# A graph layer on one core: TensorE's order by pairs of blocks, one more step of lag, and VectorE scaling 1 block of 24

## The chip, the cores and the metric

The kernel runs on one core of a Trainium2 chip. The metric is the device time in microseconds (us). Before the change it is 610.74 us, the median of three runs (609.01 to 611.61).

## The reference

100,000 nodes with 128 features, 25,000 edges sorted by destination, all in fp32.

```
h   = maximum(layernorm(x), 0)
msg = relu(h[src] + edge_attr)
agg = segment_sum(msg, dst, num_segments=100000)
h   = (1 + eps) * h + agg
out = x + relu(h @ W1 + b1) @ W2 + b2
```

## The kernel before

The nodes are worked in 196 blocks of 512 (four tiles of 128 nodes, `TILES = 4`). Messages are made in groups of 512 edges, stored to the tensor `msgs` in memory, and read back in windows for a pair of blocks (`v_t`). Each engine has a program of its own, a list of steps; step c of an engine does each stage for the block that lies that stage's lag behind c. 24 steps (`U`) stand in a loop body; the start and the end are written out. Nothing schedules at run time: an engine does its instructions in the order written, and semaphores hold it.

For one block b, the stages and the engine that does each:

- VectorE (DVE), step b: `rows_stats` (L651, two instructions) takes mean and variance of the four tiles. In odd steps it also takes those of gathered edge rows (L670). After the fourth block of a batch of four it raises `stats_ready`.
- ScalarE (ACT), in the last step of a batch: `deviations` (L976), one square root for the batch, waits for `stats_ready`. One step later VectorE turns it into factors: `reciprocals` L790, `node_factor` L796, `offsets` L800, which raises `scales_ready`.
- ACT, step b+5: `normalise` (L988), four activations that scale, shift and clamp one tile each, from `x_t` to `h_t`.
- DVE, step b+5, for pairs: `select` (L821) writes selection matrices by comparison, `edge_low` (L811) the low part of the messages; ACT writes the high part (`edge_high`, L996), once for a pair.
- TensorE (PE), step b+8: `transpose_and_sum`: four transposes of `h_t` (L1116), and on top of them in PSUM the messages times the selections (L1124, four matmuls: two of 344 and two of 168 columns).
- ACT, step b+9: `copy_h` (L1001) copies the sum from PSUM to `hT`.
- PE, step b+9: `up` (L1131), the first layer, 512 columns in two passes.
- ACT, step b+10: `bias_relu` (L1006) from PSUM to `uT`.
- PE, step b+11: `down` (L1143), the second layer, eight passes of 128 columns. For odd blocks one matmul ahead of it (L1139) adds b2; for even blocks VectorE adds b2 to `x_t` (`add_b2`, L829, step b+9).
- DVE, step b+12: `add` (L839) adds `x_t` and the result in PSUM into `o_t`, and waits for `down` (`pso_ready`). Stores and loads of x are issued from ACT's queue in even steps, by pairs of blocks.

The waits that matter below: `up(b)` waits for `copy_h(b)` and, since `ps_u` has two buffers, for `bias_relu(b-2)`; the transposes of b wait for `copy_h(b-2)`. PSUM of `down` has four buffers.

## Time and profile before

| | |
|---|---|
| median of the runs | 610.74 us (609.01 to 611.61) |
| the profiled execution, and its span | 611.5 us, span 609.8 us |
| TensorE busy | 564.7 us, 93% |
| ScalarE busy | 565.3 us, 93% |
| VectorE busy | 553.7 us, 91% |
| GpSimd busy | 336.8 us, 55% |
| chain that ended last | 84% TensorE |
| granted clock of TensorE | 0.999 of full speed |

A row of the timeline gives the start of a group of like instructions, its length, engine, line, operation, output and input, and how many. On TensorE and ScalarE an instruction's record overlaps that of the next, so what one costs its engine is the distance from its start to the next start; its own length tells when its result is there.

### The profile page before, as it was taken

Reading aid. Unit: us, or ns where it says so; the run is one execution under the profiler, and the core shown is the slowest. Engines: PE = TensorE matmul, PEld = TensorE weight load, DVE = VectorE, ACT = ScalarE, POOL = GpSimd, SP = SyncE. Lnnn points to the kernel's source line nnn. Section 1 sums busy time; section 2 is a strip of 40 time slices with the busy share of each in tenths; the row PEclk is TensorE's granted clock in tenths of the full one; section 3 lists DMA queues with packets and bytes.
Section 4 is the critical chain, followed back from the end, with each engine's and each line's share of the span. In section 5 each row is a group of like instructions: output and inputs, shape, how many; then the busy total and the mean of one; then the engine's idle time right before and its main releaser. Section 6 shows DMA issues by size and latency. Waiting matters only on the chain.

```text
span 609.8 us, 15624 instructions
## 1 busy us (share of the span) xinstructions
PE 564.7 (93%) x3585; PEld 456.3 (75%) x3631; DVE 553.7 (91%) x1423; ACT 565.3 (93%) x1332; POOL 336.8 (55%) x571
## 2 busy tenths in 40 slices
PE   1069889999999999999999999999999999999997
PEld 0047668888788788788788788788788788788785
DVE  5686999999999999999999999999999999998874
ACT  1558799999999999999999999999999999999993
POOL 7756767646556556556576556556556556521100
PEclk9999999999999999999999999999999999999999
DMA  6665999998999889899889899899899899885424
GB/s 187 184 228 179 307 292 301 301 285 301 291 274 320 278 272 309 285 279 317 260 271 328 275 278 311 275 277 319 274 278 318 266 282 326 270 265 187 135 104 150
DMA packets 123885, 162.22 MB, mean 266 GB/s; under 512 B 19987, under 2 KB 58128, under 8 KB 123852
## 3 DMA queue, kind: packets, MB, share of 16 engines
q10 hardware_dynamic: 53122, 99.67, 48.9%
q1 hardware_dynamic: 64458, 49.32, 27.2%
q0 software_dynamic: 6272, 12.86, 6.9%
q8 instruction: 12, 0.20, 0.1%
q14 instruction: 21, 0.17, 0.1%
HBM read 97.39 MB, written 64.40 MB: 265 GB/s over the span
## 4 chain that ended last, share of the span: by engine, by line
PE 84%; DMA 4%; POOL 3%; DVE 2%; issue 2%; ACT 2%; SPq 1%; ACTq 0%; POOLq 0%; DVEq 0%
PE ps_o L1143 28%; PE ps_u L1131 27%; PE ps_h L1124 15%; PE ps_h L1116 13%; POOL xs_t L526 2%; PE ps_o L1139 2%; DMA msgs<-z_t 1%; ACT h_t L988 1%; DMA v_t<-msgs 1%; POOL z_t L543 1%; DMA xs_t<-in_x,ind_t 1%; DVE stats L651 1%; DMA ind_t<-in_indices 1%; DVE o_t L839 1%; DVE z_t L688 0%
## 5 line engine op out<-in xcount | busy, mean ns | idle before, releaser
L988 ACT ACTIVATE h_t<-x_t,nbias,rstd 128x128 f32<-128x128 f32 x784 | 388.8, 829 | 1.7 <-DVE nbias L661 1.3
L1143 PEld LDWEIGHTS ps_o<-w_sb,uT 128*128 128x128 f32 x1568 | 205.1, 191 | 80.6 <-issue 65.8
L526 POOL DMA_INDIRECT xs_t<-in_x,ind_t x196 | 201.6, 1029 | 51.8 <-issue 48.3
L1131 PE MATMUL ps_u<-hT,w_sb 128*128 128x512 f32 x392 | 208.0, 612 | 7.8 <-ACT hT L1001 7.8
L1143 PE MATMUL ps_o<-w_sb,uT 128*128 128x128 f32 x1568 | 206.5, 275 | 2.4
L1006 ACT ACTIVATE uT<-ps_u,b_sb 128x512 f32<-128x512 f32 x196 | 199.5, 1018 | 2.0 <-PE ps_u L1131 1.9
L1001 ACT ACTIVATE hT<-ps_h 128x512 f32<-128x512 f32 x196 | 182.1, 929 | 4.7 <-PE ps_h L1124 3.5
L839 DVE TENSOR_TENSOR o_t<-ps_o,x_t 128x512 f32<-128x512 f32 x196 | 133.6, 682 | 30.9 <-PE ps_o L1143 29.0
L651 DVE BATCH_NORM_STATS2 stats<-x_t 128x6 f32<-128x256 f32 x392 | 147.6, 419 | 0.0
L1116 PE MATMUL ps_h<-ident,h_t 128*128 128x128 f32 x784 | 119.0, 275 | 16.4 <-issue 16.4
L1124 PE MATMUL ps_h<-sel,m_hi 128*128 128x344 f32 (+1 forms) x392 | 125.4, 334 | 6.1 <-DVE m_lo L811 6.1
L543 POOL TENSOR_SCALAR z_t<-xs_t,rstd,nbias 128x128 f32<-128x128 f32 x184 | 85.1, 468 | 76.4 <-DVE nbias L800 75.9
L1124 PE MATMUL ps_h<-sel,m_lo 128*128 128x344 f32 (+1 forms) x392 | 109.1, 298 | 0.0
L1116 PEld LDWEIGHTS ps_h<-ident,h_t 128*128 128x128 f32 x784 | 93.4, 143 | 20.6 <-issue 20.6
L821 DVE TENSOR_SCALAR sel<-offs,rel 128x344 fp32r<-128x344 f32 (+1 forms) x294 | 100.9, 399 | 0.1
L584 POOL TENSOR_TENSOR rel<-v_t,base 128x3 f32<-128x3 f32 x97 | 30.9, 318 | 106.0 <-DMA v_t<-msgs 97.9
L996 ACT ACTIVATE m_hi<-v_t 128x384 fp32r<-128x384 f32 x98 | 84.0, 857 | 0.8 <-DMA v_t<-msgs 0.7
L1124 PEld LDWEIGHTS ps_h<-sel,m_hi 128*128 128x128 f32 x392 | 75.2, 192 | 6.5 <-DVE sel L821 6.5
L1124 PEld LDWEIGHTS ps_h<-sel,m_lo 128*128 128x128 f32 x392 | 75.5, 193 | 0.0
L1131 PEld LDWEIGHTS ps_u<-hT,w_sb 128*128 128x128 f32 x392 | 63.0, 189 | 11.3 <-ACT hT L1001 9.9
L829 DVE TENSOR_TENSOR x_t<-x_t,b_sb 128x512 f32<-128x512 f32 x104 | 70.8, 681 | 0.0
L811 DVE SCALAR_TENSOR_TENSOR m_lo<-v_t,m_hi 128x384 fp32r<-128x384 f32 x98 | 53.9, 550 | 0.0
(82 smaller groups left out, 208.3 us busy)
## 6 DMA issues: line engine op xcount, KB each, us to landing
out<-o_t ACTq DMA_DIRECT2D x97, 512.0 KB, 3.5
x_t<-in_x ACTq DMA_DIRECT2D x91, 512.0 KB, 6.0
v_t<-msgs SPq DMA_DIRECT2D x294, 66.0 KB
msgs<-z_t SPq DMA_DIRECT2D x48, 264.0 KB
ea_t<-in_edge_attr SPq DMA_DIRECT2D x48, 256.0 KB
xs_t<-in_x,ind_t POOLq DMA_INDIRECT x196, 4.3
x_t<-in_x SPq DMA_DIRECT2D x6, 512.0 KB, 4.8
ind_t<-in_indices SPq DMA_DIRECT2D x43, 4.0 KB, 5.5
```

Of the source, the lines that this page charges most:

```text
L526: pool.indirect_dma_start(out=xs_t[:, slot, j, :], out_offset=None, in_=x, in_offset=bass.IndirectOffsetOnAxis(ap=ind_t[:, slot, 0, j:j + ...
L543: last = nc.gpsimd.tensor_scalar(z[:, j, 0:D], xs[:, j, :], scale[:, j:j + 1], shift[:, j:j + 1], ALU.mult, ALU.add)
L651: last = ve.bn_stats(stats[:, k, o + j:o + j + 2, :].rearrange("p a b -> p (a b)"), x_t[:, c, j:j + 2, :].rearrange("p j f -> p f j"))
L821: last = ve.tensor_scalar(sel[:, s, w, :, 0:n], offs[:, :, 0:n], rel[:, p, w:w + 1], None, ALU.is_equal)
L839: ve.tensor_tensor(o_t[:, s, :, :].rearrange("p j f -> p (j f)"), ps_o[c % 4][:], x_t[:, c, :, :].rearrange("p j f -> p (j f)"), ALU.add). ...
L988: last = sc.activation(h_t[:, c % H_SLOTS, j, :], x_t[:, c, j, :], ACT.Relu, bias=nbias[:, k, o + j:o + j + 1], scale=rstd[:, k, o + j:o + ...
L1001: sc.activation(hT[:, c % 4, :], ps_h[c % 2][:], ACT.Copy).then_inc(hT_ready, 1)
L1006: sc.activation(uT[:, c % 4, :], ps_u[c % 2][:], ACT.Relu, bias=b1_sb[:]).then_inc(uT_ready, 1)
L1116: te.matmul(ps[:, 128 * j:128 * j + 128], h_t[:, c % H_SLOTS, j, :], ident[:], is_transpose=True, start=(j == 0), stop=False, skip_group_c ...
L1124: last = te.matmul(o, part[:, s, w, :], sel[:, s, w, :, first - CUTS[w]:end - CUTS[w]], start=False, stop=(w == pieces[-1][0] and part is ...
L1131: te.matmul(ps_u[c % 2][:], w1_sb[:], hT[:, c % 4, :], start=True, stop=True).then_inc(psu_ready, 1)
L1143: last = te.matmul(ps[:, 128 * j:128 * j + 128], uT[:, c % 4, 128 * j:128 * j + 128], w2_sb[:], start=(j == 0 and not b2_by_pe(i, c)), sto ...
```

## The change

Three parts. TensorE works only in even steps, by pairs: transposes of both blocks, selections of both, `up` of the pair before, `down` of the pair before that. ScalarE copies both blocks of a pair in the odd step, and does both `bias_relu` there. The lags of `up`, `bias_relu` and `down` grow by one; that of `add` stays, and `add` moves to the end of VectorE's step. Block 20 of each 24 is no longer normalised by four activations: VectorE scales and shifts it with four instructions (`scale`), and ScalarE clamps it with one activation over 512 elements (`relu_scaled`).

```diff
-UP_LAG = 9
-RELU_LAG = 10
-DOWN_LAG = 11
+UP_LAG = 10
+RELU_LAG = 11
+DOWN_LAG = 12
 ADD_LAG = 12
...
+        def scaled_by_dve(i, c):
+            return c == 20
...
+            def scale(i, c):
+
+                if not scaled_by_dve(i, c):
+                    return
+                k, o = c // BATCH, c % BATCH * TILES
+                dve.wait_ge(scales_ready, batch_no(i, c))
+                at_least(dve, psh_ready, no(i, c) - H_SLOTS + 1)
+                for j in range(TILES):
+                    last = ve.tensor_scalar(h_t[:, c % H_SLOTS, j, :], x_t[:, c, j, :], rstd[:, k, o + j:o + j + 1],
+                                            nbias[:, k, o + j:o + j + 1], ALU.mult, ALU.add)
+                last.then_inc(scaled_ready, 1)
...
+                run(scale, i, c, NORM_LAG)
                 run(rows_stats, i, c)
-                run_product(add, i, c, ADD_LAG)
                 batch_ended = c % BATCH == 0
...
                     run_edges(edge_sum, i, c, SUM_LAG)
+                run_product(add, i, c, ADD_LAG)
...
+            def relu_scaled(i, c):
+                if scaled_by_dve(i, c):
+                    act.wait_ge(scaled_ready, i + 1)
+                    h = h_t[:, c % H_SLOTS, :, :]
+                    sc.activation(h, h, ACT.Relu).then_inc(h_ready, 1)
...
-                run_product(copy_h, i, c, COPY_LAG)
-                if not (isinstance(i, int) and i * U + c - NORM_LAG < 0):
+                if c % 2 == 1:
+                    run_product(copy_h, i, c, COPY_LAG)
+                    run_product(copy_h, i, c, COPY_LAG - 1)
+                run(relu_scaled, i, c, NORM_LAG + 1)
+                if not (isinstance(i, int) and i * U + c - NORM_LAG < 0) and not scaled_by_dve(i, (c - NORM_LAG) % U):
                     run_product(normalise, i, c, NORM_LAG)
                 if c % BATCH == BATCH - 1:
                     run(deviations, i, c)
-                run_product(bias_relu, i, c, RELU_LAG)
+                if c % 2 == 1:
+                    run_product(bias_relu, i, c, RELU_LAG)
+                    run_product(bias_relu, i, c, RELU_LAG - 1)
...
-                run_product(transpose_and_sum, i, c, PE_LAG)
-                run_product(up, i, c, UP_LAG)
-                run_product(down, i, c, DOWN_LAG)
+                if c % 2 == 0:
+                    for stage, lag in ((transpose, PE_LAG), (sum_messages, PE_LAG), (up, UP_LAG), (down, DOWN_LAG)):
+                        run_product(stage, i, c, lag)
+                        run_product(stage, i, c, lag - 1)
```

TensorE's program, two steps in the first part of the loop body, before the change (`ps_h0` and `ps_h1` are PSUM of an even and an odd block, `ps_u0` and `ps_u1` likewise; "waits" names the semaphores):

```order
L1116 MATMUL ps_h0<-ident,h_t 128x128 [waits hT_ready,h_ready]
...
L1124 MATMUL ps_h0<-sel,m_hi 128x4x86 [waits lo_ready,sel_ready]
...
L1131 MATMUL ps_u1<-hT,w1_sb 128x512 [waits uT_ready,hT_ready]
...
L1139 MATMUL ps_o3<-b2_rows,b2_ones 128x512 [waits o_ready]
L1143 MATMUL ps_o3<-w2_sb,uT 128x128 [waits uT_ready]
...
L1116 MATMUL ps_h1<-ident,h_t 128x128 [waits hT_ready,h_ready]
...
L1124 MATMUL ps_h1<-sel,m_hi 128x4x42 [waits lo_ready,sel_ready]
...
L1131 MATMUL ps_u0<-hT,w1_sb 128x512 [waits uT_ready,hT_ready]
...
L1143 MATMUL ps_o0<-w2_sb,uT 128x128 [waits uT_ready,o_ready]
```

The same place now:

```order
L1142 MATMUL ps_h0<-ident,h_t 128x128 [waits hT_ready,h_ready]
...
L1142 MATMUL ps_h1<-ident,h_t 128x128 [waits hT_ready,h_ready]
...
L1154 MATMUL ps_h0<-sel,m_hi 128x4x86 [waits lo_ready,sel_ready]
...
L1154 MATMUL ps_h1<-sel,m_hi 128x4x42 [waits lo_ready,sel_ready]
...
L1161 MATMUL ps_u0<-hT,w1_sb 128x512 [waits uT_ready,hT_ready]
L1161 MATMUL ps_u1<-hT,w1_sb 128x512 [waits uT_ready,hT_ready]
...
L1173 MATMUL ps_o2<-w2_sb,uT 128x128 [waits uT_ready,o_ready]
```

Only the first matmul of most groups is shown. The four kinds of work no longer alternate block by block, and between an `up` and the `down` that reads its result lies a whole round.

VectorE's program in the change, from the end of one even step through the odd last step of a batch to the batch's factors (L655 and L674 are the statistics, L845 is b2, L692 the message sum, L855 is `add`):

```order
L855 TENSOR_TENSOR o_t<-ps_o2,x_t 128x512 [waits xb_ready]
L655 BN_STATS stats<-x_t 128x6 [waits x_loaded1]
L655 BN_STATS stats<-x_t 128x6
L674 BN_STATS stats<-xs_t 128x6 [waits xs_gathered3_1]
...
L845 TENSOR_TENSOR x_t<-x_t,b2_sb 128x512 [waits h_ready]
...
L692 SCALAR_TENSOR_TENSOR z_t<-z_t,ea_t 128x4x128 [waits ea_loaded2]
...
L855 TENSOR_TENSOR o_t<-ps_o3,x_t 128x512 [waits stored3,pso_ready]
```

The statistics that close a batch now stand right behind an `add`, which waits for `down` of the step's own pair on TensorE.

ScalarE's program in the change, one odd step that closes a batch (L1024 is `copy_h`, L1005 `normalise`, L993 `deviations`, L1029 `bias_relu`, L1019 `edge_high`):

```order
L1024 ACTIVATE hT<-ps_h0 128x512 [waits psu_ready,psh_ready]
L1024 ACTIVATE hT<-ps_h1 128x512 [waits psu_ready,psh_ready]
L1005 ACTIVATE h_t<-x_t,nbias,rstd 128x128 [waits psh_ready,scales_ready]
L1005 ACTIVATE h_t<-x_t,nbias,rstd 128x128 x3
...
L993 ACTIVATE std<-stats,lneps 128x20 [waits stats_ready]
L1029 ACTIVATE uT<-ps_u0,b1_sb 128x512 [waits pso_ready,psu_ready]
L1029 ACTIVATE uT<-ps_u1,b1_sb 128x512 [waits pso_ready,psu_ready]
```

Both `bias_relu` of the pair now stand behind `deviations` of the same step.

## Rows read from the trace of the kernel before

**Rows 1.** Busy time by stretch (PE, weight loads, DVE, ACT, POOL), granted clock, DMA.
```profile
0.00:100.00 100.00, 61.21 (x347) 46.23 (x352) 78.03 (x218) 65.69 (x156) 72.63 (x125) 1.00 0.75 237
...
300.00:400.00 100.00, 99.52 (x642) 80.95 (x650) 96.08 (x247) 100.00 (x239) 61.35 (x99) 1.00 0.89 285
```
**Rows 2.** Timeline of ScalarE, steady part: start, length, engine, line.
```profile
304.51 0.76 ACT L976 ACTIVATE std<-stats,lneps 128x20 f32<-128x20 f32 x1
304.73 1.12 ACT L1006 ACTIVATE uT<-ps_u,b_sb 128x512 f32<-128x512 f32 x1
...
305.30 0.96 ACT L996 ACTIVATE m_hi<-v_t 128x384 fp32r<-128x384 f32 x1
305.71 1.03 ACT L1001 ACTIVATE hT<-ps_h 128x512 f32<-128x512 f32 x1
306.19 2.09 ACT L988 ACTIVATE h_t<-x_t,nbias,rstd 128x128 f32<-128x128 f32 x4
307.73 1.12 ACT L1006 ACTIVATE uT<-ps_u,b_sb 128x512 f32<-128x512 f32 x1
```
**Rows 3.** Timeline of ScalarE: the square root of a batch, first and last of 42.
```profile
99.40 0.32 ACT L976 ACTIVATE std<-stats,lneps 128x20 f32<-128x20 f32 x1
...
566.90 0.97 ACT L976 ACTIVATE std<-stats,lneps 128x16 f32<-128x16 f32 x1
```
**Rows 4.** Timeline of TensorE, two blocks in the steady part.
```profile
300.24 0.60 PE L1116 MATMUL ps_h<-ident,h_t 128*128 128x128 f32 x4
...
301.18 1.05 PE L1131 MATMUL ps_u<-hT,w_sb 128*128 128x512 f32 x2
...
302.28 1.05 PE L1143 MATMUL ps_o<-w_sb,uT 128*128 128x128 f32 x8
303.18 0.60 PE L1116 MATMUL ps_h<-ident,h_t 128*128 128x128 f32 x4
...
304.15 1.02 PE L1131 MATMUL ps_u<-hT,w_sb 128*128 128x512 f32 x2
305.01 1.05 PE L1143 MATMUL ps_o<-w_sb,uT 128*128 128x128 f32 x8
305.90 0.60 PE L1116 MATMUL ps_h<-ident,h_t 128*128 128x128 f32 x4
```
**Rows 5.** Timeline of VectorE, steady part.
```profile
302.82 0.75 DVE L651 BATCH_NORM_STATS2 stats<-x_t 128x6 f32<-128x256 f32 x2
303.50 0.42 DVE L670 BATCH_NORM_STATS2 stats<-xs_t 128x6 f32<-128x256 f32 x1
303.83 0.67 DVE L839 TENSOR_TENSOR o_t<-ps_o,x_t 128x512 f32<-128x512 f32 x1
304.42 0.68 DVE L829 TENSOR_TENSOR x_t<-x_t,b_sb 128x512 f32<-128x512 f32 x1
```
**Rows 6.** Timelines of TensorE and VectorE near the end, where VectorE waits for `down`.
```profile
601.16 1.05 PE L1143 MATMUL ps_o<-w_sb,uT 128*128 128x128 f32 x8
...
602.25 0.69 DVE L839 TENSOR_TENSOR o_t<-ps_o,x_t 128x512 f32<-128x512 f32 x1 [1.44 <-PE ps_o L1143]
```
**Rows 7.** Timeline of all engines in the fill, where ScalarE and TensorE wait.
```profile
67.66 0.41 DVE L670 BATCH_NORM_STATS2 stats<-xs_t 128x6 f32<-128x256 f32 x1
...
68.10 0.32 ACT L976 ACTIVATE std<-stats,lneps 128x20 f32<-128x20 f32 x1 [2.22 <-DVE stats L670]
...
69.12 0.60 ACT L1001 ACTIVATE hT<-ps_h 128x512 f32<-128x512 f32 x1 [0.70 <-DVE o_t L839]
...
69.77 1.13 PE L1131 MATMUL ps_u<-hT,w_sb 128*128 128x512 f32 x2 [1.77 <-ACT hT L1001]
...
70.73 0.27 PE L1116 MATMUL ps_h<-ident,h_t 128*128 128x128 f32 x1
```
**Rows 8.** One line, 100 to 500 us: `bias_relu`, length in ns (min/median/max).
```profile
L1006 ACT ACTIVATE uT<-ps_u,b_sb x141: 683/1087/1207, 99.6 to 498.8; 128x512 f32<-128x512 f32 x141
```
**Rows 9.** One line, 100 to 500 us: `select`, length in ns (min/median/max).
```profile
L821 DVE TENSOR_SCALAR sel<-offs,rel x210: 296/391/654, 101.5 to 495.8; 128x344 fp32r<-128x344 f32 x70, 128x336 fp32r<-128x336 f32 x35
```

More of the change, by code:

```diff
@@ L223, in gnn_layer @@
         scales_ready = sem("scales_ready")
+        scaled_ready = sem("scaled_ready")
         h_ready = sem("h_ready")
@@ L1107, in _, with transpose @@
             last.then_inc(s_posT, 1)
-            def transpose_and_sum(i, c):
-                s = c // 2 % M_SLOTS
+            def transpose(i, c):
                 ps = ps_h[c % 2]
@@ L1117, in transpose_and_sum, with sum_messages @@
                               start=(j == 0), stop=False, skip_group_check=True)
+            def sum_messages(i, c):
+                s = c // 2 % M_SLOTS
+                ps = ps_h[c % 2]
                 pe.wait_ge(sel_ready, pair_no(i, c) + 1)
```

## The prediction

> **What bounds the kernel now.** I read the busy time by stretch first. In the steady part ScalarE is busy 100.00 of 100 us, TensorE 99.52, VectorE 96.08 [rows 1]. Three engines so near to full say little by shares, so I went to the timelines, and counted what each engine's list costs for four blocks (one batch).
>
> ScalarE, by distances between starts: four activations of `normalise` 1.54 us (306.19 to 307.73), `bias_relu` 0.57, `copy_h` 0.48, `edge_high` 0.41, the batch's square root 0.22 [rows 2]. Four blocks: 4 x (1.54 + 0.57 + 0.48) + 2 x 0.41 + 0.22 = 11.40 us. Measured, the square root of a batch comes every (566.90 - 99.40) / 41 = 11.40 us [rows 3]. So ScalarE runs without a pause and sets the pace.
>
> TensorE, by distances: a block with b2 on TensorE 2.94 us (300.24 to 303.18), one without 2.72 (303.18 to 305.90) [rows 4]. Four blocks: 11.32 us. TensorE is only 0.08 us in 11.40 behind ScalarE. Whatever ScalarE gains beyond that is lost to TensorE.
>
> The fill is different: in the first 100 us TensorE is busy 61.21 and ScalarE 65.69 [rows 1], held by messages and statistics.
>
> **The change, part by part.**
>
> *ScalarE's work.* Per 24 blocks one `normalise` goes (1.54 us) and one activation over 512 elements comes. The trace has none of 512 elements from SBUF without bias; `edge_high` with 384 costs 0.41, `bias_relu` with 512 from PSUM 0.57 [rows 2]. I take 0.50, between them. 24 blocks cost 6 x 11.40 = 68.40 now, and 68.40 - 1.54 + 0.50 = 67.36 then. TensorE needs 6 x 11.32 = 67.92. The bound moves to TensorE, and the most the steady part can give is 0.48 us in 24 blocks: over 41 batches 3.3 us.
>
> *TensorE's order.* The same matmuls stand in another order. A round of two blocks by rows: transposes and selections 0.94 + 0.97 and 0.03 more in the `up` behind the first, 1.94 together; `up` 2 x 0.86; `down` 2 x 0.89; b2 about 0.22; 5.66 in all [rows 4]. That is what two blocks cost now, so the order saves no matmul time. What it does is to take waits apart: a copy now has `up` and `down` of older pairs, some 3.7 us, to hide behind, before the transposes that wait for it.
>
> *VectorE's work.* It has 3.92 us in 100 idle [rows 1], 2.7 in 24 blocks. Four scalings of 128 elements are added. Lower bound nothing beside that idle time; upper bound each as long as the slowest `select` of 344 elements, 0.654, so 2.6 us [rows 9]. Near the median of 0.391 four make 1.6, and with 128 elements less; I take 1.0. It lies in the idle time, so 0. If that cover were gone it would cost up to 2.6 us in 24 blocks. The new instruction on ScalarE waits for it (`scaled_ready`) one step later, behind the pair's `bias_relu` and `edge_high`; that is time enough.
>
> The `select` rows spread from 0.296 to 0.654 us for one shape [rows 9]: something holds VectorE at times. The Trainium skill ("SBUF — State Buffer", "Who interferes with whom") says that a `tensor_scalar` in a two-port mode and a GpSimd instruction lock a port pair for each other's whole length, and the scalings are of that kind. By that rule they would be worth the upper bound; by the median row the idle time still covers them. The trace agrees in kind.
>
> *The new loop.* This is the part to watch. `down` now comes a step later, but `add` keeps its lag, so VectorE's `add` at the end of an even step waits for the `down` that TensorE does late in the same round. Behind it on VectorE stand the statistics that close a batch; for these waits `deviations` on ScalarE, and behind `deviations` stand both `bias_relu` of the pair; for the first of these waits TensorE's `up` of the next round (two buffers of `ps_u`), which is ahead of the next `down`. That is a closed loop over four blocks. Its length, from the start of one `down(b)` to that of `down(b+4)`:
>
> - `down` start to `add` start, waiting: 601.16 to 602.25, 1.09 [rows 6]
> - `add` to the next instruction 0.59; two node statistics 0.68; the edge statistics' length 0.42 [rows 5]
> - to the square root's start 0.03 (68.07 to 68.10) [rows 7]
> - square root to `bias_relu` 0.22 [rows 2]; `bias_relu` itself 0.68 when nothing is ahead of it [rows 8]
> - to `up` 0.05 (69.72 to 69.77), and the waiting `up` takes 0.96 instead of 0.86, 0.10 more [rows 4, 7]
> - two `up` 1.72, and one whole round 5.66 until the `down` two pairs on [rows 4].
>
> Sum: 1.09 + 0.59 + 0.68 + 0.42 + 0.03 + 0.22 + 0.68 + 0.05 + 0.10 + 1.72 + 5.66 = 11.24 us, against TensorE's 11.32. It fits, with 0.08 us to spare. The one term that is open is `bias_relu`: its record is 0.683 long at the least and 1.087 in the median [rows 8], since ScalarE starts an instruction while those ahead still run. After a wait at `deviations` nothing is ahead, so I take 0.68; the other end makes the loop 11.64.
>
> With so little slack ScalarE can't lag and catch up freely. Five of six batches it still needs 11.40, against 11.32; it falls behind 0.08 each time, and only 0.08 of that is free. So of the 0.48 us in 24 blocks about 0.3 (four batches of 0.08) is lost again: 68.2 instead of 68.4, and 41 / 6 x 0.2 = 1.4 us gained in all.
>
> *The ends.* At the end TensorE has one `up` and one `down` more behind the last transposes (one more step of lag): 0.86 + 0.89 = 1.75 us [rows 4], which in the fill were done in idle time. In the fill VectorE's waits now pass on through the loop; ScalarE has already waited 2.22 us for statistics there [rows 7]. Bounds: a loss of 3 us, a gain of 3 us if TensorE by pairs fills its 38.8 us of idle time better [rows 1]. I take 0.5 lost.
>
> **Sum.** Against the profiled execution: 611.5 - 1.4 + 1.75 + 0.5 = 612.4. That execution stands 0.8 above the median of 610.74; on the median's scale the forecast is 611.6. What a measurement of this kernel can tell from no change is about 0.5%, some 3 us: below 607.7 is faster, above 613.8 slower.
>
> **The rivals.**
>
> *Slower: the loop is the bound (0.36).* If `bias_relu` takes its median length, or two or three handovers cost 0.1 more each than in the fill's rows, or VectorE's statistics come late, the loop decides from 11.32 up, and from 11.40 it is a loss. At 11.64: 41 x 0.24 = 9.8 us, with the 2.25 of the ends 611 + 12 = 623; at 11.45 to 11.5 it is 615 to 617. For it: 0.08 us to spare, on rows that were never in this order. Against it: the lengths without a queue ahead are read from rows, and in the loop that queue is empty. If the scalings were at their upper bound (0.65 each), VectorE would have no idle time, would reach its `add` late once in 24 blocks, and add to the same loss.
>
> *Faster (0.14).* ScalarE gets its whole 0.48 us in 24 blocks (-3.3 us) and the fill gets shorter by 3 us, since the pairs decouple the engines that now wait for each other there; the ends cost 1.75. 610.7 - 3.3 - 3 + 1.75 = 606.2. Against it: the fill is held by messages, not by TensorE's order.
>
> *No change in measure (0.50).* The forecast, with the steady part between 0 and 3.3 us faster and the ends between 1 and 4 us slower: 608 to 613.8. Within it lies that the change doesn't do what it says: the relief of ScalarE is without effect since the loop takes all of it.
>
> **How the numbers follow.** The forecast's case holds 0.50 and is 608 to 613.8. The range takes in the slower case up to a loop of 11.6 us, 621, and most of the faster one, from 606.5. Left out is a loop above that and a better fill, together under 2 in 10. Chances: faster 0.14, same 0.50, slower 0.36.
>
> **What would show it.** In the changed profile: the square root of a batch every 11.36 us (11.32 if only TensorE bounds, 11.5 or more if the loop does); ScalarE below 100% busy in the steady part, its idle time in front of L993 and released by the statistics L674; no wait of TensorE at the copies, small ones at L1161 put down to `bias_relu` (L1029); VectorE idle in front of L855 in even steps, released by `down`; a `bias_relu` behind the square root about 0.68 long; the scalings between 0.1 and 0.65 each. The last transposes should end earlier before the span's end than now. I am wrong if the batch comes under 11.3 us, or if it is long while ScalarE doesn't wait at L993.

## The result: 1.1% slower, and the profile after

After the change the median is 618.54 us (616.29 to 619.60, four runs), before 611.17 us (609.01 to 611.69, four runs): ratio 1.0111, interval 1.0087 to 1.0136. It is slower by more than the bound of 0.5%; the forecast was 611.6 and "no change in measure", with a range from 606.5 to 621 that holds the measured time.

Where the time went, in the profiled executions (spans 609.8 and 617.6 us), by the starts of the batches' square roots:

| | before | after | difference |
|---|---|---|---|
| start to the 7th square root (the fill) | 99.4 | 104.2 | +4.8 |
| 41 batches | 467.5 | 471.2 | +3.7 |
| the last whole batch | 11.4 | 11.6 | +0.2 |
| last square root to the end | 31.5 | 30.6 | -0.9 |
| span | 609.8 | 617.6 | +7.8 |

The profile's page after: busy time by engine, granted clock in 40 slices, and the chain that ended last.

```profile
PE 569.6 (92%) x3631; PEld 461.0 (75%) x3631; DVE 555.9 (90%) x1455; ACT 558.0 (90%) x1308; POOL 330.9 (54%) x571
...
PEclk9999899999999999999999999999999999999999
...
PE 72%; DVE 11%; issue 5%; POOL 4%; DMA 3%; ACT 2%; SPq 1%; DVEq 1%; ACTq 0%; POOLq 0%
```

Three engines are at 90 to 92% of the whole span. By stretch (columns as in [rows 1]):

```profile
0.00:100.00 100.00, 59.09 (x326) 45.17 (x327) 73.79 (x209) 60.75 (x144) 70.64 (x124) 0.97 0.74 230
300.00:400.00 100.00, 98.98 (x636) 80.08 (x635) 96.30 (x253) 97.09 (x228) 58.48 (x100) 1.00 0.90 287
```

ScalarE, 100.00 before [rows 1], is idle 2.9 us in 100. The waits between 100 and 500 us (who waited for whom: us, times, longest) say for what:

```profile
DVE o_t L855 <- PE ps_o L1173: 17.0, 28, 0.7
ACT std L993 <- DVE stats L674: 7.7, 6, 1.4
PE ps_u L1161 <- ACT uT L1029: 3.0, 6, 0.7
```

These are the three handovers of the predicted loop: `down` to `add`, statistics to `deviations`, `bias_relu` to `up`. But the second and third happen six times, not in each of 35 batches. Five batches in a row take 11.38 to 11.42 us with few exceptions (the longest 11.63), and the sixth 11.8 to 12.2, most often 12.0. The sixth is the one in which VectorE does the four scalings. This is one such sixth batch, from its square root at 299.21 (the last statistics for it start at 298.76) to the next at 311.41, all engines (start, length, engine, line; idle time and its releaser at the end):

```profile
298.76 0.42 DVE L674 BATCH_NORM_STATS2 stats<-xs_t 128x6 f32<-128x256 f32 x1
...
299.21 0.41 ACT L993 ACTIVATE std<-stats,lneps 128x20 f32<-128x20 f32 x1
...
303.44 0.68 DVE L855 TENSOR_TENSOR o_t<-ps_o,x_t 128x512 f32<-128x512 f32 x1
...
304.04 1.10 DVE L815 TENSOR_SCALAR h_t<-x_t,rstd,nbias 128x128 f32<-128x128 f32 x4
...
305.06 0.77 DVE L655 BATCH_NORM_STATS2 stats<-x_t 128x6 f32<-128x256 f32 x2
305.30 0.63 ACT L1013 ACTIVATE h_t<-h_t 128x512 f32<-128x512 f32 x1
...
305.82 1.65 ACT L1005 ACTIVATE h_t<-x_t,nbias,rstd 128x128 f32<-128x128 f32 x4
...
309.69 0.68 DVE L855 TENSOR_TENSOR o_t<-ps_o,x_t 128x512 f32<-128x512 f32 x1
...
310.29 0.76 DVE L655 BATCH_NORM_STATS2 stats<-x_t 128x6 f32<-128x256 f32 x2
...
310.98 0.40 DVE L674 BATCH_NORM_STATS2 stats<-xs_t 128x6 f32<-128x256 f32 x1
...
311.41 0.32 ACT L993 ACTIVATE std<-stats,lneps 128x20 f32<-128x20 f32 x1 [1.44 <-DVE stats L674]
...
311.64 0.67 ACT L1029 ACTIVATE uT<-ps_u,b_sb 128x512 f32<-128x512 f32 x1
...
312.45 1.10 PE L1161 MATMUL ps_u<-hT,w_sb 128*128 128x512 f32 x2 [0.60 <-ACT uT L1029]
```

The four scalings take 1.02 us (304.04 to 305.06). In the whole batch VectorE has no pause, so it doesn't wait for `down` either: from statistics to statistics (298.76 to 310.98) it works for 12.22 us. So in the long batch it is VectorE's own work that holds the statistics back, and the loop through `down` is open at that point. ScalarE has done its shorter work (the clamp costs 0.52, from 305.30 to 305.82) and waits 1.44 us for the statistics; TensorE then waits 0.60 for `bias_relu`. The time given to VectorE came back as a wait of the engine that was relieved.

In an ordinary batch VectorE waits for `down`, and its last statistics start only 0.45 to 0.6 us ahead of the square root, about as long as they take. VectorE has nothing in reserve when the scalings come. In the kernel before, they start 1.0 to 1.8 us ahead.

### The profile page after: what moved, and what is told of

It reads as the page before. It is cut to its first block, busy times and chain, and to the rows that moved or that the text cites. A ratio compares the mean times of both kernels' runs of the same rounds, so it can differ in the third digit from the quotient of the medians.

```text
span 617.6 us, 15672 instructions
## 1 busy us (share of the span) xinstructions
PE 569.6 (92%) x3631; PEld 461.0 (75%) x3631; DVE 555.9 (90%) x1455; ACT 558.0 (90%) x1308; POOL 330.9 (54%) x571
## 4 chain that ended last, share of the span: by engine, by line
PE 72%; DVE 11%; issue 5%; POOL 4%; DMA 3%; ACT 2%; SPq 1%; DVEq 1%; ACTq 0%; POOLq 0%
PE ps_u L1161 24%; PE ps_o L1173 23%; PE ps_h L1154 13%; PE ps_h L1142 10%; DVE stats L655 3%; PE ps_o L1169 2%; POOL xs_t L530 2%; DVE o_t L855 2%; DVE sel L837 2%; POOL z_t L547 1%; DMA v_t<-msgs 1%; DVE stats L674 1%; DMA xs_t<-in_x,ind_t 1%; ACT uT L1029 1%; DVE x_t L845 1%
## 5 line engine op out<-in xcount | busy, mean ns | idle before, releaser
L1005 ACT ACTIVATE h_t<-x_t,nbias,rstd 128x128 f32<-128x128 f32 x752 | 316.0, 527 | 2.6 <-DVE nbias L665 1.3
L1161 PE MATMUL ps_u<-hT,w_sb 128*128 128x512 f32 x392 | 189.4, 606 | 9.5 <-ACT uT L1029 9.5
L855 DVE TENSOR_TENSOR o_t<-ps_o,x_t 128x512 f32<-128x512 f32 x196 | 134.1, 684 | 40.6 <-PE ps_o L1173 39.2
L655 DVE BATCH_NORM_STATS2 stats<-x_t 128x6 f32<-128x256 f32 x392 | 146.9, 416 | 0.0
L1029 ACT ACTIVATE uT<-ps_u,b_sb 128x512 f32<-128x512 f32 x196 | 126.3, 715 | 2.6 <-PE ps_u L1161 2.6
L1142 PE MATMUL ps_h<-ident,h_t 128*128 128x128 f32 x784 | 103.7, 276 | 20.7 <-issue 17.2
L1154 PE MATMUL ps_h<-sel,m_hi 128*128 128x344 f32 (+1 forms) x392 | 115.5, 322 | 5.7 <-DVE m_lo L827 5.7
L1161 PEld LDWEIGHTS ps_u<-hT,w_sb 128*128 128x128 f32 x392 | 68.8, 190 | 64.3 <-issue 58.6
L1024 ACT ACTIVATE hT<-ps_h 128x512 f32<-128x512 f32 x196 | 108.0, 621 | 2.3 <-PE ps_h L1154 1.5
L1142 PEld LDWEIGHTS ps_h<-ident,h_t 128*128 128x128 f32 x784 | 90.0, 143 | 23.4 <-issue 21.0
L1154 PE MATMUL ps_h<-sel,m_lo 128*128 128x344 f32 (+1 forms) x392 | 104.3, 299 | 0.0
L837 DVE TENSOR_SCALAR sel<-offs,rel 128x344 fp32r<-128x344 f32 (+1 forms) x294 | 96.7, 383 | 0.0
L845 DVE TENSOR_TENSOR x_t<-x_t,b_sb 128x512 f32<-128x512 f32 x104 | 70.3, 676 | 0.0
L1019 ACT ACTIVATE m_hi<-v_t 128x384 fp32r<-128x384 f32 x98 | 54.8, 559 | 0.0
```

The lines of the kernel that those rows point to most:

```text
L655: last = ve.bn_stats(stats[:, k, o + j:o + j + 2, :].rearrange("p a b -> p (a b)"), x_t[:, c, j:j + 2, :].rearrange("p j f -> p f j"))
L837: last = ve.tensor_scalar(sel[:, s, w, :, 0:n], offs[:, :, 0:n], rel[:, p, w:w + 1], None, ALU.is_equal)
L855: ve.tensor_tensor(o_t[:, s, :, :].rearrange("p j f -> p (j f)"), ps_o[c % 4][:], x_t[:, c, :, :].rearrange("p j f -> p (j f)"), ALU.add). ...
L1005: last = sc.activation(h_t[:, c % H_SLOTS, j, :], x_t[:, c, j, :], ACT.Relu, bias=nbias[:, k, o + j:o + j + 1], scale=rstd[:, k, o + j:o + ...
L1024: sc.activation(hT[:, c % 4, :], ps_h[c % 2][:], ACT.Copy).then_inc(hT_ready, 1)
L1029: sc.activation(uT[:, c % 4, :], ps_u[c % 2][:], ACT.Relu, bias=b1_sb[:]).then_inc(uT_ready, 1)
```

## The experiments

Each comes with the ratio to the kernel before on the same chip and its interval; the length of batches is read in the one profile of each kernel.

The expectations name theories by letters. A: the loop through the late `down` is what the changed order brings; there the scaling costs, in the old order it is free, and a later `add` opens the loop. C, the rival: the scaling is a lump of 1.02 us that VectorE can't take in, whatever the order and the lag. E: the sixth batch of the order by pairs is long since ScalarE's loop ends in it. L and M come from the later runs and are told there.

### The parts alone

The order by pairs without any scaling:

```diff
         def scaled_by_dve(i, c):
-            return c == 20
+            return False
```


> The changed kernel, but VectorE scales no block: all 196 are normalised by ScalarE as before the change; the order by pairs and the lags stay. In the changed kernel the batch (four blocks, from one square root L993 to the next) takes 11.38 us in most cases and 12.0 in the one batch of six that holds the scaled block. Theory A (VectorE's four scalings, about 1.02 us, lie in a loop of VectorE, ScalarE and TensorE that has less slack than that, so they cost 0.6 a time): every batch 11.38 to 11.40, no wait of ScalarE at L993 in the steady part, and 7 x 0.63 + 0.8 in the fill = 5 us less, about 613.5 us. Theory B (the loop through the late down costs this also without the scalings, which only happen to lie where it shows): within 1 us of 618.5, with long batches left.

The old order with the scaling of one block in 24:

```diff
+                run(scale, i, c, NORM_LAG)
                 run(rows_stats, i, c)
...
+                run(relu_scaled, i, c, NORM_LAG + 1)
-                if not (isinstance(i, int) and i * U + c - NORM_LAG < 0):
+                if not (isinstance(i, int) and i * U + c - NORM_LAG < 0) and not scaled_by_dve(i, (c - NORM_LAG) % U):
```


> The kernel before, with only the scaling of block 20 of 24 moved to VectorE; TensorE's order, the lags and the place of add are those of before. Theory A (VectorE's idle time can be saved up over several batches as long as its statistics do not stand behind a late down): no batch of 12 us, ScalarE relieved by 1.02 us in 24 blocks, down to TensorE's 67.92 to 68.0 us instead of 68.4, so 608 to 609 us. Theory C (a scaling costs VectorE more than a batch's idle time in any order): a batch of 12.0 us in six, and about 614 us.

Measured: pairs alone 614.58 us, ratio 1.0036 (1.0018 to 1.0054); scaling alone 613.25, ratio 1.0030 (1.0018 to 1.0041). Each part costs by itself, by the ratios about 2.2 and 1.8 us, and both together (6.8) more than the sum. In the pairs without scaling five batches take 11.39 and the sixth 11.66. The old order has a batch of 11.9 to 12.2 behind one of about 11.25, where two took 22.8 before. That is also in VectorE's rows (timeline of the old order with scaling, all engines), though no `down` comes a step later there:

```profile
299.78 0.60 DVE L815 TENSOR_SCALAR h_t<-x_t,rstd,nbias 128x128 f32<-128x128 f32 x2
300.29 0.76 DVE L655 BATCH_NORM_STATS2 stats<-x_t 128x6 f32<-128x256 f32 x2
...
306.09 0.41 DVE L674 BATCH_NORM_STATS2 stats<-xs_t 128x6 f32<-128x256 f32 x1
...
306.53 0.32 ACT L993 ACTIVATE std<-stats,lneps 128x20 f32<-128x20 f32 x1 [0.61 <-DVE stats L674]
...
311.61 0.88 ACT L1005 ACTIVATE h_t<-x_t,nbias,rstd 128x128 f32<-128x128 f32 x2 [0.41 <-DVE nbias L804]
```

The statistics come 0.61 us late and the batch's factors 0.41. These two waits are 1.02 us; the pair of batches (23.4 where 21.7 would be ScalarE's work) lost some 0.7 more, which no single wait shows. The last statistics start 1.8 us ahead of the square root before the scaled batch and 0.44 after it. That reserve is not enough, since the scalings count twice: they delay VectorE by 1.02 us, and bring ScalarE to its square root 1.02 us earlier. So A, which had 608 to 609 us here, falls: the old order has no `down` a step later, and still VectorE is late behind the scalings. C is met in kind (a batch of 12.0, and 613.25 where it had about 614).

### Two scaled, and half a scaled block

```diff
-            return c == 20
+            return c in (12, 20)
```


> The changed kernel with two blocks of 24 scaled by VectorE (12 and 20) instead of one. Theory A: two batches of six at 12.0 instead of 11.38, so 0.63 us more in each 24 blocks, 7.5 x 0.63 = 4.7 us more: 623 us. Theory D (the relief of ScalarE counts and the batch of 12 us has another cause): less than 618.5 us.

VectorE scales two tiles of the block, ScalarE does the other two by `normalise` and clamps 256 elements:

```diff
-                for j in range(TILES):
+                for j in range(2):
...
+                half = scaled_by_dve(i, c)
-                for j in range(TILES):
+                for j in range(2 if half else 0, TILES):
...
-                    h = h_t[:, c % H_SLOTS, :, :]
+                    h = h_t[:, c % H_SLOTS, 0:2, :]
```


> The changed kernel, but VectorE scales only two of the four tiles of block 20 of 24, and ScalarE normalises the other two; its activation over 512 elements becomes one over 256. By theory C VectorE has about 0.4 us idle in a batch: 0.51 us of scaling nearly fits, the batch takes 11.66 to 11.75 us instead of 12.0, and the run takes 614.6 to 615.5 us. By a theory that the handover to ScalarE is what costs (the wait for scaled_ready), not its length: the batch stays at 12.0 and the run at 618.

Two scaled: 617.76 us, ratio 1.0106 (1.0081 to 1.0131), no slower than one. A's 623 was wrong. In the profiles the 41 batches did get longer, 472.5 us for 471.2 with one, but by less than A had, and the fill was 4 us shorter (100.2 for 104.2), which is not explained. The batch of the second scaled block (place 12) takes about 11.6, and that of place 20 about 11.95, 69.1 for six batches (4 x 11.39 + 11.6 + 11.95), 0.7 over the 68.4 before, where one scaled block had 0.55. Why place 12 is 0.35 us shorter than place 20 was not taken apart. Half scaled: 614.26, ratio 1.0045 (1.0024 to 1.0065); the batch of place 20 takes 11.38 to 11.50, less than the 11.66 to 11.75 expected, and the theory of the handover, with 12.0 and 618, falls. 0.51 us more on VectorE nearly fits, 1.02 does not. This agrees with the wait of VectorE for `down`, 17.0 us in 400, on average 0.48 in each batch: that much it can catch up before its statistics come late.

### ScalarE's program without a loop

The pairs without scaling again, ScalarE's steps written out from the first to the last:

```diff
-            with eng.Fori(1, ROUNDS) as i:
-                for c in range(U):
-                    step(i, c)
-            for n in range(ROUNDS * U, N_BLOCKS + lag):
+            if not unrolled:
+                with eng.Fori(1, ROUNDS) as i:
+                    for c in range(U):
+                        step(i, c)
+            for n in range(U if unrolled else ROUNDS * U, N_BLOCKS + lag):
```


> The changed kernel without scaling, and ScalarE's loop of 24 steps written out for all blocks (the other engines keep theirs), so ScalarE has no branch at the end of 24 steps. In the kernel without scaling one batch in six takes 11.66 us instead of 11.39, and it is the one in which the loop ends; ScalarE's normalise starts 0.66 us behind edge_high there instead of 0.41. Theory E (the branch and the two transfers behind it keep ScalarE's sequencer from running ahead): no batch of 11.66, 7 x 0.27 = 1.9 us less, about 612.7 us. Rival F (the 0.27 comes from TensorE's or VectorE's loop end, or from loading of instructions): the batch stays, or every batch gets longer, 614.5 us or more.

613.68 us, ratio 1.0042 (1.0027 to 1.0058). The batch of 11.66 became 11.45 to 11.48, as expected. The time of 612.7 was missed, and the whole isn't told apart from the 614.58 with the loop, ratios 1.0042 and 1.0036. So in this kernel the jump back of ScalarE's loop costs some 0.2 us in 24 blocks. It doesn't cost that everywhere: the kernel before has the same loop on ScalarE, and its sixth batches take 11.39 to 11.47 us; with `add` at 13 and no scaling (below) the batch with ScalarE's first jump back takes 11.39 us. The cost was seen only where the statistics come just in time.

### One more step for `add`

If VectorE can't use its idle time because each `add` waits for a `down` of the same round, an `add` one step later should free it. The special order of the first blocks reaches further then, so here VectorE's first 48 steps are written out and not 24. The lag of 13 with 24 steps written out gave no time: a store would read `o_t` without waiting for the `add` that writes it.

```diff
-ADD_LAG = 12
+ADD_LAG = 13
...
-            for c in range(U):
-                step(0, c)
-            with eng.Fori(1, ROUNDS) as i:
+            for n in range(first * U):
+                step(n // U, n % U)
+            with eng.Fori(first, ROUNDS) as i:
...
-                pipeline(dve, step, ADD_LAG)
+                pipeline(dve, step, ADD_LAG, 2)
```


> The changed kernel with add one step later (lag 13 instead of 12), so that VectorE's add never waits for a down of the same round of TensorE; VectorE's first 48 steps are written out instead of 24, which the longer lag needs. So far the scaling alone, in the old order, cost 1.5 us, and without it the order by pairs cost 2.8. Theory A (the add that waits for the late down closes the loop that has no slack): no wait of ScalarE at L993 in the steady part, the batch with the scaled block at 11.4 or below instead of 12.0, the fill about 3 us shorter, 611 us or less. Theory C (the scaling overfills VectorE's batch: 10.9 us of work and 1.02 more, wherever add stands): the batch with the scaled block stays at 11.9 to 12.0, and the run above 615 us.

The same without scaling:

> The same as the run before it in this call, but VectorE scales no block. Theory A: as without the scaling and with lag 12 (614.6 us), less what the loop costs in the fill, 1 to 3 us: 611.5 to 613.5. Theory C says the same of the steady part: batches of 11.39 and one of 11.66 in six; if the fill is not held by this loop, 614 to 615 us. The difference to the run before it is the price of the scaling without the loop: about 0 or negative by A, 3 to 4 us by C.

Measured: 625.52 us, ratio 1.0225 (1.0190 to 1.0261), and 622.48, ratio 1.0172 (1.0132 to 1.0212). Neither theory was met. The scaled batch took 10.37, 10.38 and 10.42 us in three places: 11.39 less 1.02, ScalarE's whole saving, so A is right in what a later `add` does and C falls there. But four batches had 14.8 to 16.8 us (13.9 to 14.7 without scaling), and where A had 611 us or less it took 625.5. Between 100 and 500 us VectorE waited in the run with scaling:

```profile
DVE rstd L800 <- issue: 15.3, 4, 4.9
...
DVE stats L655 <- issue: 6.1, 4, 2.1
```

"issue" is a wait for nothing that the profile shows. Each follows a jump back of VectorE's loop. What is left of A and C together is theory L: VectorE has idle time enough, but in either order the `add` at 12 keeps it from using it for a lump; and the new stalls are the loading of the loop's instructions. Its rival M: the stalls belong to the later `add`.

### VectorE's loop and the lag, taken apart

Four kernels, with the change of ScalarE's experiment above made for VectorE (or for both), and the lag of `add` at 12 or 13:

| | lag of `add` | VectorE | ScalarE |
|---|---|---|---|
| lag 13, VectorE out | 13 | written out | loop |
| lag 12, VectorE out | 12 | written out | loop |
| lag 13, both out | 13 | written out | written out |
| two rounds out | 12 | 48 steps out, then loop | loop |

> The changed kernel with its scalings, the add of a block one step later on VectorE (13 for 12), and VectorE's program written out from the first step to the last, so that it has no loop. Theory L (the late add keeps VectorE from using its idle time; the stalls of 2.5 to 5 us of the two runs with 13 are VectorE loading the instructions of its loop at the jump back): no such stall, five batches at 11.39 and the scaled one between 10.37 and 10.66, 68.35 to 67.3 before's 68.4 per six, so 604 to 606 us against 611.2. Theory M (the stalls belong to the later add, a wait for another engine): four gaps of 3 us or more again, 620 us or more.

> The changed kernel with the add at 12 as it was, VectorE's program written out, without a loop. Theory L: the scaled batch stays at 12.0, since the add is as late as before, 617.5 to 619 us, with no other change. A rival, that VectorE's jump back is what costs in that batch: 12.0 falls to 11.4 and the time to 614 us.

> The add at 13, the scalings kept, and both VectorE's and ScalarE's programs written out. Theory L: as the version with VectorE alone written out, and 0.2 us less in each of seven batches where ScalarE's loop ended: 602 to 605 us, the fastest of all. Theory M: 618 us or more.

> The changed kernel with the add at 12, and VectorE's first 48 steps written out instead of 24, its loop behind them. Theory L (loading of the loop's instructions, since the loop stands further on in the program): stalls of 2.5 to 5 us at VectorE's jumps back as in the two runs with 13, 626 to 632 us. Theory M (the stalls belong to the add at 13): none, 618 to 619 us as the changed kernel.

Measured, in this order: 608.19 us, ratio 0.9940 (0.9919 to 0.9961); 617.22, ratio 1.0095 (1.0069 to 1.0121); 608.45, ratio 0.9954 (0.9938 to 0.9969); 640.09, ratio 1.0465 (1.0437 to 1.0494).

*The stalls are the loop's place, not the lag.* With the lag at 12 and only 24 more steps written out ahead of the loop, four batches take 17.6 to 19.0 us. Timeline of VectorE there; its branch instruction starts at 303.11:

```profile
304.72 0.69 DVE L855 TENSOR_TENSOR o_t<-ps_o,x_t 128x512 f32<-128x512 f32 x1
306.57 0.76 DVE L655 BATCH_NORM_STATS2 stats<-x_t 128x6 f32<-128x256 f32 x2 [1.17 <-issue]
307.25 0.26 DVE L794 RECIPROCAL rstd<-std 128x20 f32<-128x20 f32 x1
307.43 0.30 DVE L837 TENSOR_SCALAR sel<-offs,rel 128x344 fp32r<-128x344 f32 x1
312.56 0.70 DVE L837 TENSOR_SCALAR sel<-offs,rel 128x336 fp32r<-128x336 f32 x2 [4.83 <-issue]
```

and the queue that loads instructions, 100 to 500 us (packets, MB, share), first in this kernel:

```profile
q14 instruction: 28, 0.23, 0.2%
```

then in the changed kernel:

```profile
q14 instruction: 7, 0.06, 0.0%
```

So the rival M falls, which had no stalls at lag 12. L has the place right and the size wrong: it expected 626 to 632 us, and it took 640.09. The lag 13 run without a loop on VectorE has 15 packets and none of these stalls: a program that runs straight on loads more than the changed kernel, and hides it. The body of the loop is the same in both kernels, 279 recorded instructions from branch to branch; what differs is where it begins. The Trainium skill ("Runtime: NRT & Kernel Launch", "Instruction fetch mechanics") says that a taken branch to a page outside the small window an engine holds must fetch it before going on, and that the pages are 16 KiB of 256 instructions. The trace agrees in kind: four times as many packets where the stalls are. By the page's figure, as an estimate, 279 instructions are more than one such page, and it would depend on the start whether they touch two or three. At which start the stalls set in was not tried.

*The `add` at 12, which waits for the newest `down`, is the cause in the steady part.* The two kernels with VectorE written out differ in this lag alone. With the lag at 12 and no loop on VectorE the scaled batch stays at 11.6 to 12.0 (L: 12.0; the 0.2 us that it is shorter on average than in the changed kernel may be the jump back, the rival's share), and ScalarE waits at the square root six times as before, 6.5 us in all. With 13 (and VectorE alone written out) it takes 10.37 to 11.07. The waits of that kernel for `down` between 100 and 500 us:

```profile
DVE o_t L856 <- PE ps_o L1174: 5.1, 14, 0.4
```

5.1 us where 17.0 stood, and no wait of ScalarE for the statistics. Its square roots, timeline of ScalarE around a scaled batch:

```profile
280.74 0.54 ACT L994 ACTIVATE std<-stats,lneps 128x20 f32<-128x20 f32 x1
292.13 0.58 ACT L994 ACTIVATE std<-stats,lneps 128x20 f32<-128x20 f32 x1
302.84 0.32 ACT L994 ACTIVATE std<-stats,lneps 128x20 f32<-128x20 f32 x1
```

11.39, then 10.71. The 41 batches take 463.2 us (467.5 before), 67.8 for six. Theory L expected 604 to 606, and it came to 608.19: the batches gave what was expected at most in places, since 10.37 is reached in two of six scaled batches and the others are longer, and the last square root to the end is 32.7 us, 1.1 more than before. Writing out ScalarE too was expected at 602 to 605 us, and brought nothing that can be told from ScalarE's loop (608.45 and 608.19).

What the later `add` changes is how far VectorE is ahead. Timeline of all engines, the last statistics of the two batches that end at 292.13 and 302.84:

```profile
290.23 0.41 DVE L675 BATCH_NORM_STATS2 stats<-xs_t 128x6 f32<-128x256 f32 x1
...
302.39 0.41 DVE L675 BATCH_NORM_STATS2 stats<-xs_t 128x6 f32<-128x256 f32 x1
```

They start 1.90 us ahead of their square root, and 0.45 after the scalings: the lump came out of the reserve. With `add` at 12 there was 0.45 to 0.6 to begin with.

The pace is then TensorE's. Its timeline, the transposes at the start of two rounds that lie a batch apart:

```profile
292.49 1.04 PE L1143 MATMUL ps_h<-ident,h_t 128*128 128x128 f32 x8
...
303.82 1.04 PE L1143 MATMUL ps_h<-ident,h_t 128*128 128x128 f32 x8
```

That is 11.33 us, and 11.31 to 11.34 in all its batches, the scaled one too, 68.0 for six; the prediction had 67.92. This reading, from the traces alone, explains why L's 604 to 606 was out of reach: what ScalarE saves beyond TensorE's 11.33 only lets it run ahead of TensorE, and the pairs' longer drain (1.6 us, below) stays.

### Is the order by pairs needed?

The old order, the scaling, `add` at 13, VectorE written out (`pipeline` changed as above). Against the old order with scaling:

```diff
-ADD_LAG = 12
+ADD_LAG = 13
...
-                pipeline(dve, step, ADD_LAG)
+                pipeline(dve, step, ADD_LAG, True)
```


> The kernel before with its old order of TensorE, the scaling of one block in 24 by VectorE, the add of a block at 13 steps for 12, and VectorE's program written out. Theory L: the late add is all that keeps the scaling from fitting, and the order by pairs is not needed for it: the scaled batch takes 10.4 to 10.9 us, the others 11.39, 604 to 608 us, no slower than the same by pairs (608.2). A rival, that the order by pairs is what gives ScalarE its saving: the scaled batch stays over 11.3 and the time at 611 us or more.

608.82 us, ratio 0.9953 (0.9938 to 0.9968). Timeline of ScalarE in the same place:

```profile
280.77 0.41 ACT L994 ACTIVATE std<-stats,lneps 128x20 f32<-128x20 f32 x1
292.16 0.44 ACT L994 ACTIVATE std<-stats,lneps 128x20 f32<-128x20 f32 x1
303.22 0.31 ACT L994 ACTIVATE std<-stats,lneps 128x20 f32<-128x20 f32 x1
```

Five batches of 11.39 and one of 11.06: 68.0 us for six, and TensorE's floor by the prediction was 67.92. The batch didn't reach the 10.4 to 10.9 expected, and the time was 0.8 us above the 604 to 608 that L gave. The rival, with 611 us or more, falls. The last statistics start 2.9 to 3.3 us ahead of the square root before all but one of the scaled batches here, and 1.5 to 2.1 after them. The gain comes without the pairs. Which of the two is faster isn't told: the intervals (0.9919 to 0.9961 and 0.9938 to 0.9968) overlap. Both beat the kernel before by about 0.5%.

### The fill

The 4.8 us there were not taken apart by an experiment of their own. The one pair of kernels that differ in the lag of `add` alone (both with VectorE written out) has 103.0 at lag 12 and 100.1 at 13, so the `add` at 12 accounts for some 2.9 us in these two profiles. Profiles at lag 12 in pairs have the 7th square root at 104.2 (changed), 101.8 (no scaling), 102.0 (no scaling, ScalarE out), 104.0 (half), 103.0 (VectorE out), 101.5 (two rounds out), but 100.2 with two scaled; the old order 99.4, 99.9 with scaling, 99.2 at lag 13; pairs at lag 13 98.5 to 101.0. One profile each, so single values are rough; the order by pairs at lag 12 is behind the old in all seven. The timeline of the changed kernel, all engines, shows the same loop at work:

```profile
73.67 1.24 ACT L1029 ACTIVATE uT<-ps_u,b_sb 128x512 f32<-128x512 f32 x2
...
74.48 3.75 PE L1161 MATMUL ps_u<-hT,w_sb 128*128 128x512 f32 x4 [4.05 <-ACT uT L1029]
...
78.03 1.91 PE L1173 MATMUL ps_o<-w_sb,uT 128*128 128x128 f32 x8
...
79.98 0.69 DVE L855 TENSOR_TENSOR o_t<-ps_o,x_t 128x512 f32<-128x512 f32 x1 [3.95 <-PE ps_o L1173]
...
81.70 0.32 ACT L993 ACTIVATE std<-stats,lneps 128x20 f32<-128x20 f32 x1 [3.30 <-DVE stats L674]
```

and the same stretch by busy time and granted clock (the last three columns: clock, DMA share, GB/s):

```profile
70.00:80.00 10.00, 5.95 (x16) 3.39 (x15) 5.98 (x18) 7.37 (x17) 7.33 (x11) 0.66 0.95 320
```

TensorE waits 4.05 us for `bias_relu`; behind it the granted clock is 0.66 over these 10 us, so most of them at 1.2 GHz and not 2.4, and four passes of `up` take 3.75 us instead of 1.88 (306.03 in the steady part), eight of `down` 1.91 instead of 1.05. That is 2.7 us of a slower clock within the loop, and each of VectorE and ScalarE passes it on. Before, the stretch had the clock at 1.00 and TensorE busy 9.17 of 10 us. The low clock alone can't be the cause of the 4.8 us: the version at lag 13 with VectorE out also shows 0.66 there, and has its 7th square root at 100.1. It waits less for the matmuls that are slow.

## Where the prediction was right and where it was wrong

The range held the time; the case held most likely (608 to 613.8) did not, and by the prediction's own bound of 613.8 the kernel is slower. It was the rival with 0.36, priced at 615 to 617 for a mean batch of 11.45 to 11.5. Measured 11.49 and 618.5, which is 1.5 to 3.5 us more than it gave. That rival ("the loop is the bound") names late statistics of VectorE among its causes, and they came late, but by a mechanism that the sum had put at nothing. That the time lies inside the range is in part luck: the steady part and the fill both went the wrong way, and the width left for a slower loop covered them.

- **What bounds the kernel.** Right: ScalarE sets the pace before, and the five ordinary batches still take its 11.38 to 11.39. TensorE's floor of 67.92 for 24 blocks is right too: with `add` at 13 TensorE takes 11.33 a batch, 68.0 for six, by pairs as in the old order. The 67.8 of ScalarE's square roots by pairs lies under it, since ScalarE runs ahead of TensorE.
- **VectorE's work, the step that failed.** Four scalings took 1.02 us, taken 1.0. "It lies in the idle time, so 0" was not. The 2.7 us of idle time in 24 blocks were counted as if they could be spent in one place. Nearly all of them are waits for `down`, 14.2 us in 400 in the kernel before, 0.4 in each batch (waits between 100 and 500 us, kernel before):

```profile
DVE o_t L839 <- PE ps_o L1143: 14.2, 42, 0.5
```

An engine that waits in each round for the newest result gets ahead only as far as that result lets it: by pairs, with `add` at 12, not at all. A lump of 1.02 us delays the next statistics by what the idle time and the reserve up to them don't cover, while ScalarE, relieved of as much, is there sooner. The prediction gave the cover's loss 2.6 us in 24 blocks at most, but tied it to slow scalings. Shown by the runs: half a block nearly fits; one step more for `add`, and nothing else changed, makes it fit (617.22 to 608.19 us); the old order shows both as well.

- **ScalarE's work.** Taken 1.54 - 0.50 = 1.04 saved. The clamp costs 0.52, and the scaled batch of 10.37 is 1.02 shorter. Right, but only seen once the statistics are in time.
- **The new loop.** It exists and runs through the three handovers named. Its terms, as far as they can be read, fit in the batch shown: statistics' start to square root 0.43 (taken 0.45), to `bias_relu` 0.23 (0.22), `bias_relu` start to `up` 0.81 (0.73), its record 0.67 without anything ahead (0.68, not 1.087). In ordinary batches neither ScalarE nor TensorE waits in it, as forecast with 11.24 against 11.32; in the sixth VectorE doesn't wait for `down`, so there it is not closed, and VectorE's work takes its place. Its whole length was not measured. The step on which the forecast rested, that ScalarE loses 0.08 in five batches of six, had no counterpart: those take 11.38, and what there was to lose was lost in the sixth.
- **The steady part.** Forecast 1.4 us gained, measured 3.7 lost. Six batches: 5 x 11.39 + 12.0 = 68.95 against 68.40. The pairs alone have 0.2 of that (5 x 11.39 + 11.66 = 68.61), most of it at the end of ScalarE's loop, a cost that wasn't in the sum.
- **The ends.** The drain: from the first transpose of the last pair to the end 13.23 us before (596.59 to 609.82), and after 617.63 - 602.81 = 14.82, so +1.6 for the +1.75 forecast. Counted from the last square root the end came 0.9 earlier, because ScalarE had waited 1.01 us ahead of that. The fill: forecast +0.5, bounds 3 to either side, measured +4.8. That is the largest term that was mis-sized; it was held to be limited by messages, while by the waits read there the loop through `down` decided too. How much of the 4.8 is its share stays open beyond the 2.9 us that go with the lag of `add`.
- **The port lock.** The prediction read a spread "for one shape" from the `select` rows; the row has two, 344 and 336 elements, and doesn't tell what held them. By the lock that it cites from the Trainium skill ("SBUF — State Buffer", "Who interferes with whom") the scalings would have been long beside a GpSimd instruction. Between 100 and 500 us they are, in ns (min/median/max):

```profile
L815 DVE TENSOR_SCALAR h_t<-x_t,rstd,nbias x20: 332/335/405, 165.9 to 443.2; 128x128 f32<-128x128 f32 x20
```

Four take 1.02 us by their starts in the batch shown, and the longest record is 0.07 above the shortest. There GpSimd works beside them (timeline of GpSimd), and in the fill, ahead of that stretch, the four are longer (timeline of VectorE):

```profile
303.81 0.97 POOL L547 TENSOR_SCALAR z_t<-xs_t,rstd,nbias 128x128 f32<-128x128 f32 x2 [1.74 <-DVE nbias L804]
```

and

```profile
96.66 1.62 DVE L815 TENSOR_SCALAR h_t<-x_t,rstd,nbias 128x128 f32<-128x128 f32 x4
```

The 0.65 each that was the upper bound isn't seen in the steady part; it decides nothing there. What made the four at 96.66 take 1.62 us, for 1.10 in the batch shown, was not tried.

From the changed kernel's profile the last rows of the drain and the first transposes of the last pair, timeline of all engines:

```profile
602.81 1.04 PE L1142 MATMUL ps_h<-ident,h_t 128*128 128x128 f32 x8
...
613.76 0.69 DVE L855 TENSOR_TENSOR o_t<-ps_o,x_t 128x512 f32<-128x512 f32 x1 [0.20 <-PE ps_o L1173]
```

## What to carry to other kernels

Idle time of an engine covers added work only if the engine can get ahead: ask what each idle piece waits for, and whether that wait is for something made in the same round. If it is, count the idle time and the reserve between the added work and the next result that others need, and not the share over a stretch. One more step of lag for the consumer at the end of the pipe turned a ratio of 1.0095 into 0.9940, both with VectorE's program written out. Half of the lump nearly fitted here, though it brought no gain either (ratio 1.0045).

## What the runs showed of the hardware beyond that

- Where a loop stands in an engine's program can decide. The same loop of VectorE (279 recorded instructions) behind 24 more written-out steps loaded instructions at each of its four jumps back and stood 5.6 us each time on average (18.5 and 4.0 us in four); 617.2 us without a loop, 640.1 with it so placed (ratios 1.0095 and 1.0465).
- A program of VectorE or ScalarE written out to its end cost nothing that can be measured (1.0095 against 1.0111; 1.0042 against 1.0036).
- A wait of TensorE of 4 us in the fill was followed by matmuls at about half speed, 3.75 us for 1.88 us of work.
